# Gate and block products on two strips of 64 columns, input-weight and carry products as whole matmuls

### What does this kernel compute?

```python
def step(h, i):
    x = jnp.take(h_e, i, axis=1)
    row = jnp.take(norm_adjT, i, axis=1)
    x_par = jnp.einsum('bj,bjd->bd', row, h)
    iou = x @ W_ioux.T + b_ioux + x_par @ W_iouh.T + b_iouh
    r, z = jnp.split(iou, 2, axis=1)
    r, z = (jax.nn.sigmoid(r), jax.nn.sigmoid(z))
    hc = jnp.tanh(x @ W_coux.T + b_coux + x_par * r @ W_couh.T + b_couh)
    h_new = z * x_par + (1.0 - z) * hc
    h = jax.lax.dynamic_update_slice(h, h_new[:, None, :], (0, i, 0))
    return (h, None)
h_out, _ = jax.lax.scan(step, h_e, jnp.arange(n))
```

### What does the change do?

`STRIP` goes from 32 to 64, so gate and block products become two matmuls of 64 output features instead of four of 32. `own` and `carry` call the new `whole`, one matmul of all 128 output features. Operands, columns streamed, order and waits stay.

```diff
-        PAD, STREAM, STRIP = 64, 32, 32
+        PAD, STREAM, STRIP = 64, 32, 64
...
+            def whole(o, lhsT, rhs, start, stop):
+
+                return nc.tensor.matmul(o, lhsT, rhs, start=start, stop=stop, skip_group_check=True)
+
...
-                    ins = strips(bank[:, m % 2 * 256:(m % 2 + 1) * 256], w[:, k, col:col + P],
+                    ins = whole(bank[:, m % 2 * 256:(m % 2 + 1) * 256], w[:, k, col:col + P],
                                  featq[:, k].rearrange("p q b -> p (q b)"), m % 2 == 0 and k == 0, False)
...
-                            last = strips(o, newrows[:, sp_, g, c * P:c * P + P], sel[:, (s * (s - 1) // 2 + sp_) % RD, g],
+                            last = whole(o, newrows[:, sp_, g, c * P:c * P + P], sel[:, (s * (s - 1) // 2 + sp_) % RD, g],
                                           sp_ == 0 and c == 0 and g == 0, sp_ == s - 1)
```

### What did one profiled run look like?

How to read it: one execution, slowest core, us unless ns; L and a number is a source line. 1 busy time by engine, 2 the same in 40 slices (tenths; PEclk the granted TensorE clock), 3 DMA queues, 4 the chain that set the end, 5 groups by cost and what they waited for, 6 DMA issues and landing times.

```text
span 5327.3 us, 214336 instructions
## 1 busy us (share of the span) xinstructions
PE 4080.9 (77%) x87777; PEld 2786.8 (52%) x87777; DVE 2868.7 (54%) x10135; ACT 1393.6 (26%) x4301; POOL 1630.1 (31%) x3032
## 2 busy tenths in 40 slices
PE   7999999999999999995675666666766667666665
PEld 4655555555555565554445444444454454444543
DVE  3454444444444444442465665656656656666566
ACT  2222222222222222220232332323323323233232
POOL 1111111111111111110353443434434444344454
PEclk9999999999999999997897988979979898899897
DMA  2111111111111110105102002021020020200201
GB/s 80 28 40 28 39 39 32 31 39 36 31 28 39 39 35 29 38 16 169 60 22 77 24 23 73 24 66 34 19 77 24 27 73 19 74 27 19 81 24 24
DMA packets 254642, 227.40 MB, mean 43 GB/s; under 512 B 153824, under 2 KB 213856, under 8 KB 252768
## 3 DMA queue, kind: packets, MB, share of 16 engines
q1 hardware_dynamic: 230752, 181.64, 11.5%
q0 software_dynamic: 6144, 16.79, 1.4%
q10 hardware_dynamic: 16896, 16.78, 1.0%
HBM read 164.76 MB, written 50.40 MB: 40 GB/s over the span
## 4 chain that ended last, share of the span: by engine, by line
PE 15%; issue 13%; DVE 10%; POOL 7%; ACT 3%; DMA 2%; SPq 1%; POOLq 1%; ACTq 0%; DVEq 0%
PE R L801 5%; PE C L801 4%; PE Z L801 4%; POOL bgt L1094 3%; POOL sums L1097 3%; PE X L801 2%; ACT g_r L987 1%; DMA newrows<-in_adj_cols 1%; DVE xz L1190 1%; DVE ps_ L1202 1%; DVE avu L1211 1%; POOL sel L1071 1%; ACT g_c L987 1%; POOL pairs L1080 1%; DVE newrows L1287 1%
## 5 line engine op out<-in xcount | busy, mean ns | idle before, releaser
L801 PE MATMUL R<-xz,wh_iou 128*32 128x32 f32 x16384 | 342.4, 209 | 394.8 <-DVE xz L1223 327.7
L801 PEld LDWEIGHTS R<-xz,wh_iou 128*32 128x32 f32 x16384 | 244.0, 117 | 634.8 <-DVE xz L1223 511.6
L1094 POOL TENSOR_TENSOR bgt<-pairs,newrows 128x192 f32<-128x192 f32 (+5 forms) x768 | 300.7, 392 | 708.7 <-DVE newrows L1238 678.6
L987 ACT ACTIVATE g_r<-R,bias 128x32 f32<-128x32 f32 x1024 | 238.9, 284 | 1021.8 <-PE R L801 1021.8
L239 PE MATMUL O<-w,hT 128*128 128x256 f32 x2048 | 466.1, 381 | 25.9 <-ACT hT L333 25.9
L222 PE MATMUL HP<-w,agg 128*128 128x512 f32 x1024 | 456.9, 594 | 12.1 <-ACT agg L338 12.1
L1190 DVE TENSOR_TENSOR xz<-g_r,xz 128x32 f32<-128x32 f32 x1024 | 247.7, 263 | 391.1 <-ACT g_r L987 391.1
L239 PEld LDWEIGHTS O<-w,hT 128*128 128x128 f32 x2048 | 386.5, 190 | 125.6 <-issue 77.3
L801 PE MATMUL C<-xz,wh_co 128*32 128x32 f32 x16384 | 292.1, 208 | 175.6 <-DVE xz L1190 143.8
L519 DVE TENSOR_TENSOR hb<-HP,b1r 128x512 f32<-128x512 f32 x256 | 177.0, 691 | 451.2 <-PE HP L222 451.2
L801 PEld LDWEIGHTS C<-xz,wh_co 128*32 128x32 f32 x16384 | 219.6, 118 | 274.6 <-DVE xz L1190 232.7
(11 more groups left out here) (131 smaller groups left out, 8540.8 us busy)
## 6 DMA issues: line engine op xcount, KB each, us to landing
adj_in<-in_adj SPq DMA_DIRECT2D x32, 1024.0 KB, 5.4
pairs<-in_adj_pairs SPq DMA_DIRECT2D x64, 448.0 KB, 3.5
x_in<-in_x SPq DMA_DIRECT2D x32, 512.0 KB, 6.3
x<-xa SPq DMA_DIRECT2D x32, 512.0 KB, 3.0
state<-x ACTq DMA_DIRECT2D x32, 512.0 KB, 9.6
newrows<-in_adj_cols SPq DMA_DIRECT2D x32, 512.0 KB, 3.6
sel<-in_adj_cols SPq DMA_DIRECT2D x32, 512.0 KB, 4.2
out<-newrows POOLq DMA_DIRECT2D x128, 128.0 KB, 2.5
```

Source lines behind the costliest of these rows:

```text
L801: last = nc.tensor.matmul(o[j:j + STRIP], lhsT[:, j:j + STRIP], rhs, start=start, stop=stop, skip_group_check=True)
L987: nc.scalar.activation(dst[:, m % 2, :], src, f, bias=bias[:, m:m + 1]).then_inc(gate_done, 1)
L1094: step(nc.gpsimd.tensor_tensor(bgt[:, d, :, 0:m].rearrange("p (g b) m -> p g b m", b=GB), c.rearrange("p (g b) m -> p g b m", b=GB), h, AL ...
```

### How fast was the old version?

| | before |
|---|---|
| median of 3 runs | 5339.72 us (5327.38 to 5341.79) |
| the profiled execution's own time | 5328.96 us |
| its span | 5327.3 us |
| PE / PE weight load busy | 77% / 52% |
| DVE / ACT / POOL busy | 54% / 26% / 31% |
| mean granted TensorE clock | 0.916 |
| PE instructions | 87777 |

### What did the forecast say?

The prediction took the scan to be bound by each node's ring of short operations, with no engine full. Gains of 20 + 45 + 5 = 70 us took 5340 to 5270 us, range 5190 to 5345 us.

### Did it help?

Change in run time: +2.6%.

The changed kernel takes 5472.88 us (median of 4 runs, 5458.19 to 5490.71) against 5339.14 us: ratio 1.0256, 95% interval 1.0217 to 1.0296. It is slower by 134 us, outside the range of the prediction.

What follows compares the result with a forecast made beforehand.

Steps and rivals of the forecast that it cites:

- No engine is full: In the scan, nodes are rings of short operations; faster gate products help only between their last input and the gate behind.
- Each new one costs 1.3 to 2 old ones: Gate products in the scan: half the records, each costing more, save 0 to 56 us over 512 nodes; 20 us taken.
- The rival: Two-strip weight loads no longer hidden, or full clock granted less often: 0.14 us twice per node, 143 us lost; chance 0.16.
- Block products, 45 us: Between the halves, half the instructions should halve 149 us of issue gaps, 75 us; 45 us counted as gain.
- Input-weight and carry products, 5 us: A quarter of the records at equal columns, mostly beside the ring; 5 us gained for fewer stalls in the carry.

### Why was the prediction wrong?

The main cause: beside whole input-weight and carry products, gate products on two strips leave TensorE at 1.2 GHz for much of the scan, and at that level TensorE has no slack in a node. The nodes come in groups of 8, with 8 groups to a half; from one node to the next inside a group there are 448 steps. 230 of them ran at the half level of the clock instead of 56, at 4.62 us instead of 3.50 us; together the 448 took 1890 us instead of 1637 us. With the gates alone put back on four strips the kernel took 5149 us, 3.1% less than the kernel before. With the gates left on two strips but streaming 64 columns, half of them zeros, it took 5192 us at a clock of 0.950 instead of 0.829.

- **"No engine is full" in the scan, so the gates count only by what they put on the ring.** The ring is the chain of short operations from one node's inputs to the next node's. This step failed. It holds at 2.4 GHz, where TensorE still waits after the change. At 1.2 GHz R, Z, C and the piece of the input-weight products need 3.86 us one behind the other, in 20.00 of 20 us without a gap, and in the first seven groups of a half TensorE was idle for 0.05 us or less of each half-level step of 4.4 to 6.0 us. With four-strip gates beside the same whole products such steps lay in the first three groups alone; they took 3.9 to 4.1 us there, with 0.3 to 0.5 us of waiting left, where two-strip gates took 4.4 to 4.8 us. I had not added up what one node asks of TensorE at the half level.
- **"Each new one costs 1.3 to 2 old ones", so 20 us gained on the ring.** This failed too. A new gate record costs 2.8 old ones at the full level and 3.9 at the half level: 28 to 29 ns from start to start instead of 10 ns, 50 to 52 ns instead of 13 ns. A group of 16 takes 0.66 us where 32 took 0.46 to 0.51 us. With fewer instructions I had looked at their count only. Halving the records of the block products, which stream 64 columns, did keep their time (14 ns to 29 ns for each); the gate records stream 32.
- **What the slower group cost by itself.** Little: nodes at the full level take 3.69 us against 3.65 us. The kernel that kept the full clock at two strips is 43 us slower than the one with four-strip gates (5192 and 5149 us). The changed kernel is about 260 us slower than it (ratios 1.0256 and 0.9770 to a kernel before of 5319 us). So some six sevenths of the cost of the gates came with the clock. The split is rough, since the longer stream also lifted nodes that ran at the half level before the change.
- **The rival: weight loads less hidden, or the full clock granted less often; 143 us lost on the gates, with a chance of 0.16 for slower.** The gate groups got slower and the clock fell, as it said; that it is the weight loads that slow the groups is not shown. It was priced too low because it took 0.14 us twice per node from a moment at which TensorE still waited for the ring, the last group of a half, and did not ask what happens once it no longer waits. The price of that is in the 253 us by which the 448 steps grew.
- **Block products, 45 us.** Right in kind, too small: the gaps marked issue in them fell from 149 to 2.3 us, not to half. With whole products and four-strip gates, the two-strip block products alone took the kernel from 5223 to 5149 us, 74 us; with everything as changed they gain 2.0%. The seven stages between the halves went from 651 to 565 us, of which 36 us come with the whole products and not with the block products.
- **Input-weight and carry products, 5 us.** Mis-sized, and of changing sign. Alone they gain 96 us (5223 us against 5319 us), mostly in the steps from group to group, 412 to 355 us. These held 54 us of gaps marked issue, of which 0.8 us were left; the forecast had counted such gaps in the block products alone. Beside two-strip gates whole products lose: two-strip gates alone cost 1.4%, with whole products added 4.6%.
- **The parts do not add up; I had costed each by itself.** Two-strip gates and whole products each cut the steps from group to group alone, 412 to 380 and to 355 us, and together they took 427 us. Half-level steps in the first seven groups number 10 before, 21 with whole products, 55 with two-strip gates and 147 with both.

What stays open is why the clock stays low with this pair. In the stretch from 2912 to 2932 us TensorE's records cover all of 20.00 us and the granted clock is 0.50, the half level. The Trainium skill, "TensorE: Matmul & The Clock Gate", section "Part 1: The HAM clock gate", says that activity releases the throttle; this stretch, full of records, was not released. Shown is that the kernel with 64 columns streamed in each gate matmul, at nearly the same pace of records, kept the full clock in 435 of the 448 steps, and that with input-weight and carry products in the same two-strip form as the gates 81 steps were at the half level and not 230 (5246 us, 0.899). In the latter no time is lost at turns between strips and whole matmuls, 0.10 to 0.14 us each. Whether these turns have a part in holding the clock down is not shown: whole products behind four-strip gates have such turns too, and kept 0.915.

### What carries over to other kernels?

Before changing the form of matmuls in a latency-bound loop, add up TensorE's time for one turn of the loop at 1.2 GHz. Here a loop with slack at 2.4 GHz and none at 1.2 GHz stayed at the slow level for up to 113 us at a time. Read the granted clock by stretch beside every step, and judge the parts of a combined change together as well as alone. A lower instruction count is worth having where gaps are marked issue; look for these gaps in the whole loop, and take them out where it costs no pace. Here the best kernel, 5149 us, had whole products and two-strip block products, and left the gates, with their 32 streamed columns, on four strips.

### What did the runs show of the hardware that was not expected?

- In gate products that stream 32 columns, the records of float32 matmuls 32 features wide on four column strips follow each other every 10 ns at the full clock, those 64 features wide on two strips every 28 to 29 ns. With 64 columns streamed it is 14 ns on four strips (block products) and 28 to 31 ns on two. The Trainium skill, "TensorE: Matmul & The Clock Gate", section "Wait — 56ns, not 53.3ns?", gives a least start-to-start of about 25 ns for a matmul; the two strips agree with it, the four strips' 10 and 14 ns do not.
- Streaming 32 columns of zeros more in each gate matmul raised the granted clock of the run from 0.829 to 0.950 and made the kernel 4.7% faster.
- A stretch in which TensorE's records cover 20.00 of 20.00 us was granted 1.2 GHz throughout.
- Turning from strips to whole matmuls cost 0.10 to 0.12 us at the full and 0.12 to 0.14 us at the half level.
- Gaps marked issue on TensorE, 239 us behind the first node with 87777 records in the run, were 10 us with 45025.
